# A graph layer and a routed feed-forward: where block 1's rows are kept, when the third layer's weights are loaded, and how far ahead rows are scattered

**Profiler page.** The page is one execution under the profiler, slowest core; times in us unless marked ns, Lnnn a source line. Parts: engine busy times, 40 slices in busy tenths (PEclk is TensorE's granted clock), DMA queues, the critical chain, the costliest instruction groups (busy, mean ns, idle before and its releaser), DMA issues. The chain is left out here.

```text
span 2625.2 us, 63699 instructions
## 1 busy us (share of the span) xinstructions
PE 2067.7 (79%) x16848; PEld 1585.0 (60%) x16849; DVE 1712.3 (65%) x5628; ACT 1043.2 (40%) x3237; POOL 1785.9 (68%) x1823
## 2 busy tenths in 40 slices
PE   5547777777788778788888888888888877778886
PEld 4435555555556556566666666666666656667665
DVE  5546556566666666676777777777888886655332
ACT  3523233233333333333334344444565444544443
POOL 1067777777777777777777777777776555665654
PEclk9768888888888888898999899999999998988998
DMA  4573433434333344443443444443443365554544
GB/s 160 169 190 107 110 107 108 108 107 109 108 108 109 108 108 109 108 109 108 108 109 108 109 109 108 109 109 108 124 121 93 87 172 135 118 107 109 104 88 57
DMA packets 163840, 298.00 MB, mean 114 GB/s; under 512 B 40896, under 2 KB 102558, under 8 KB 163680
## 3 DMA queue, kind: packets, MB, share of 16 engines
q0 software_dynamic: 96384, 238.69, 36.0%
q1 hardware_dynamic: 53760, 52.01, 6.6%
q10 hardware_dynamic: 13568, 5.85, 0.8%
HBM read 250.47 MB, written 47.53 MB: 114 GB/s over the span
## 5 line engine op out<-in xcount | busy, mean ns | idle before, releaser
L804 POOL DMA_INDIRECT arena<-node_rows,column_data x1568 | 1490.4, 951 | 538.9 <-issue 474.7
L1253 PE MATMUL bank<-arena 128*128 128x260 f32 x3904 | 1058.6, 419 | 2.6 <-DVE arena L1821 2.6
L1253 PEld LDWEIGHTS bank<-arena 128*128 128x128 f32 x3904 | 784.6, 210 | 207.1 <-DVE arena L1821 87.5
L1821 DVE SCALAR_TENSOR_TENSOR arena<-bank,arena 128x512 f32<-128x512 f32 x976 | 664.2, 683 | 1.1 <-issue 1.0
L1788 DVE TENSOR_TENSOR_SCAN scan_ring<-flag_ring,bank 32x128 f32<-32x128 f32 x244 | 99.1, 406 | 449.4 <-PE bank L1304 434.4
L1776 DVE TENSOR_TENSOR arena<-bank,col_ring 128x512 f32<-128x512 f32 x488 | 325.8, 668 | 17.2 <-ACT col_ring L926 17.2
L1035 ACT ACTIVATE arena<-bank 128x1024 bf16<-128x1024 bf16 x244 | 249.8, 1024 | 219.4 <-PE bank L1278 219.4
L1028 ACT ACTIVATE acc<-acc,keep x976 | 260.5, 338 | 174.0 <-DVE acc L1862 103.0
L939 ACT ACTIVATE score_ring<-arena 128x32 f32 x244 | 63.0, 258 | 581.6 <-SPq L664 482.7
L836 POOL DMA_INDIRECT out_dram<-arena x108 | 170.8, 1581 | 157.7 <-DVE arena L1979 91.2
L1278 PE MATMUL bank<-ident_b,arena 128*128 128x128 bf16 x1952 | 211.5, 237 | 83.4 <-DVE arena L1776 80.2
(11 more groups left out here) (278 smaller groups left out, 2135.9 us busy)
## 6 DMA issues: line engine op xcount, KB each, us to landing
arena<-node_rows,column_data POOLq DMA_INDIRECT x1568
arena<-slot_rows SPq DMA_DIRECT2D x54, 260.0 KB, 3.1
node_rows<-acc SPq DMA_DIRECT2D x7, 910.0 KB, 10.2
arena<-in_x SPq DMA_DIRECT2D x7, 768.0 KB, 4.8
out_dram<-acc SPq DMA_DIRECT2D x7, 768.0 KB
ew<-in_L_ffn_expert_w SPq DMA_DIRECT2D x18, 256.0 KB
flag_rows<-ew SPq DMA_DIRECT2D x8, 512.0 KB, 8.2
flag_ring<-flag_rows ACTq DMA_DIRECT2D x244, 16.0 KB
```

The source lines that it names most:

```text
L804: pool.indirect_dma_start(raw(g % SLOTS)[:, j * ROW:(j + 1) * ROW], None, node_rows, bass.IndirectOffsetOnAxis(ap=idx_tab[:, g * TILES + j ...
L1253: last = pe.matmul(bank[6 + v % 2][:, 0:ROW], onehot32(v)[:, j * P:(j + 1) * P], weighted(v)[:, j * ROW:(j + 1) * ROW], start=(j == 0), st ...
L1821: dve.scalar_tensor_tensor(parts[:, q, 0:HEAD_DIM], weight[:, q, :].to_broadcast([P, 2 * HEADS, HEAD_DIM]), CAP, rows[:, q, 0:HEAD_DIM], A ...
```

**Starting point.**

| | before |
|---|---|
| median of 3 runs | 2619.7 us |
| the profiled execution's own time | 2626.94 us |
| its span | 2625.2 us |
| TensorE busy / weight loads | 2067.7 us / 1585.0 us |
| VectorE / ScalarE / GpSimd busy | 1712.3 / 1043.2 / 1785.9 us |
| granted TensorE clock, mean | 0.901 |
| GpSimd, gathers of the edge phase (L804) | 1490.4 us in 1568 |
| GpSimd, adds into the output (L836) | 170.8 us in 108, idle before them 157.7 us |

**Task.**

```python
# x: (6250, 256); src, dst: (200000,), sorted by dst
x = x + gat(layernorm(x), src, dst)   # 4 heads of 64; softmax over a node's incoming edges and itself
x = x + ffn(layernorm(x))

def ffn(f):                           # E = 6 experts, TOP_K = 2
    rh = relu(f @ router_w1 + router_b1)
    p = softmax(rh @ router_w2 + router_b2)
    top_w, top_i = top_k(p, 2);  g = softmax(top_w)
    h1 = relu(einsum('bsd,edh->bseh', f, expert_w1) + expert_b1)
    h2 = relu(einsum('bseh,ehf->bsef', h1, expert_w2) + expert_b2)
    o  = einsum('bsef,efo->bseo', h2, expert_w3) + expert_b3
    return sum(take(o, top_i) * g)    # only the two chosen experts count
```

**Modification.**

- Block 1's normalised rows get a place of their own, `ew3[:, 0:YN]`, where x's rows stood while blocks 0 to 2 were routed; they are written one window a step in steps 231 to 237. Block 2's are written in steps 242 and 243 instead of 244 and 245. The two windows of the router and their transposes move behind that place.
- The third layer's weights, which fill the whole of `ew3`, are loaded behind tile 2's load instead of ahead of the first tile; only TensorE's first third-layer product waits for them.
- Blocks 4, 5 and 6 begin their routing two tiles sooner (tiles 2, 9, 16 for 4, 11, 18).
- GpSimd scatters all 14 pieces of block 2 before tile 0 (before: 8, and two before each of tiles 1 to 3), three pieces before each of tiles 6 to 10, then two per tile. The last piece of block 3, 4, 5, 6 and of the spares stands before tile 10, 17, 24, 31, 37 (before: 12, 19, 26, 33, 39).
- The ring of output tiles `og` has four places for three.

```diff
@@ -66,7 +66,7 @@
 LAST_STAGE, SPACING = 11, 7
-RING = 8
+RING, OG = 8, 4
 assert UNROLL * 34 == NG + NW - 1 - 40
@@ -84,7 +84,9 @@
-AGAIN_AT = {STEPS - 2: (1, range(0, 3)), STEPS - 1: (1, range(3, BW)), STEPS: (2, range(0, 3)), STEPS + 1: (2, range(3, BW))}
+X_LEFT = LAST_LOOPED + ROUTE_SPACING * (ROUTED_FIRST - 1) + 5
+AGAIN_AT = {X_LEFT + 2 + t: (1, (t,)) for t in range(BW)}
+AGAIN_AT.update({STEPS - 2: (2, range(0, 4)), STEPS - 1: (2, range(4, BW))})
 SCALED_AT = {1: (0, 1), 2: (2, 3), 3: (4,), 4: (5, 6)}
@@ -107,7 +109,7 @@
 def first_tile_of(b):
-    return SPACING * (b - ROUTED_FIRST) - 3
+    return -3 if b == ROUTED_FIRST else SPACING * (b - ROUTED_FIRST) - 5
@@ -451,12 +453,12 @@
         YN = BW * RW
-        yn = [column_data[:, LIST * 2 * TILES - YN:LIST * 2 * TILES]] + [raw((NG + i) % SLOTS)[:, 0:YN] for i in range(3)]
+        yn = [column_data[:, LIST * 2 * TILES - YN:LIST * 2 * TILES]] + [ew3[:, 0:YN]] + [raw((NG + i) % SLOTS)[:, 0:YN] for i in range(3)]
         at = [raw_at + 3 * RAW]
...
         def yn_of(b):
-            return 0 if b == 0 else 1 + (b - 1) % 3
+            return b if b < 2 else 2 + (b - 2) % 3
@@ -470,14 +472,14 @@
         xt, h1t, h2t, gated_bias = ([late(2 * TT) for _ in (0, 1)] for _ in range(4))
-        og = [late(2 * TT) for _ in range(3)]
+        og = [late(2 * TT) for _ in range(OG)]
         gate_of = [late(2) for _ in range(RING)]
...
         xrow = ew3[:, 0:BW * DIM]
-        ywin = [ew3[:, BW * DIM + i * DIM:BW * DIM + (i + 1) * DIM] for i in (0, 1)]
-        ywin_t, rwin_t = ew3[:, BW * DIM + 2 * DIM:BW * DIM + 3 * DIM], ew3[:, BW * DIM + 3 * DIM:BW * DIM + 3 * DIM + P]
+        ywin = [ew3[:, YN + i * DIM:YN + (i + 1) * DIM] for i in (0, 1)]
+        ywin_t, rwin_t = ew3[:, YN + 2 * DIM:YN + 3 * DIM], ew3[:, YN + 3 * DIM:YN + 3 * DIM + P]
@@ -570,7 +572,7 @@
             sem(n) for n in ("moe_consts", "moe_step", "sums_set", "both_set", "rank_ps", "pos_set"))
-        scattered, lists_set, xg_in = sems("scattered", 4), sem("lists_set"), sems("xg_in", 2)
+        scattered, lists_set, xg_in = sems("scattered", 5), sem("lists_set"), sems("xg_in", 2)
         r_sum, r_scaled, r_ps, r_set, logits_read, ranks_read, x_added, yn_again, yn_named = (
@@ -683,9 +685,7 @@
-            sp.wait_ge(p3_lg_ps, ROUTED_FIRST)
             sp.wait_ge(sums_set, ROUTED_FIRST * BW)
-            load_experts(ew3, e_w3)
@@ -707,7 +707,7 @@
                 sp.wait_ge(lists_set, i + 1)
-                for place in range(4):
+                for place in range(5):
                     if uses_of(place, AFTER[i]):
@@ -725,6 +725,10 @@
                 sp.dma_start(xg[j % 2], slot_rows[bass.ds(row, TT), :].rearrange("(p s) d -> p (s d)", s=2)).then_inc(xg_in[j % 2], 16)
+                if j == TILES_AT[1]:
+
+                    sp.wait_ge(p3_lg_ps, ROUTED_FIRST)
+                    load_experts(ew3, e_w3)
@@ -811,7 +815,8 @@
                         pool.wait_ge(yn_again, b * BW)
-                        pool.wait_ge(yn_named, b)
+                    if b == ROUTED_FIRST - 1:
+                        pool.wait_ge(yn_named, 1)
                 for n in which:
@@ -834,26 +839,26 @@
                     pool.indirect_dma_start(out, bass.IndirectOffsetOnAxis(ap=name_of[j % RING][:, s:s + 1], axis=0),
-                                            og[j % 3][:, s * DIM:(s + 1) * DIM], None, compute_op=ALU.add).then_inc(joined, 16)
+                                            og[j % OG][:, s * DIM:(s + 1) * DIM], None, compute_op=ALU.add).then_inc(joined, 16)
...
-            def pairs_at(j):
-
-                if j == 0:
-                    return range(0, 4)
-                if j < 4:
-                    return range(j + 3, j + 4)
-                return range(j + 1, j + 2) if j >= 6 else ()
+            ROWS = (NB - 2) * 2 * BW + SPARE_WINDOWS * EXPERTS
+
+            def rows_until(j):
+
+                if j < 6:
+                    return 2 * BW
+                return min(2 * BW + 3 * (j - 5), 4 * BW) if j <= 10 else min(4 * BW + 2 * (j - 10), ROWS)
...
             for j in range(NT):
-                for at in pairs_at(j):
-                    b, n = 2 + at // BW, 2 * (at % BW)
+                for at in range(rows_until(j - 1) if j else 0, rows_until(j)):
+                    b, n = 2 + at // (2 * BW), at % (2 * BW)
                     if b < NB:
-                        scatter_rows(b, range(n, n + 2))
-                    elif 2 * (at - (NB - 2) * BW) < SPARE_WINDOWS * EXPERTS:
-                        scatter_spares(range(2 * (at - (NB - 2) * BW), 2 * (at - (NB - 2) * BW) + 2))
+                        scatter_rows(b, (n,))
+                    else:
+                        scatter_spares((at - (NB - 2) * 2 * BW,))
                 add_tile(j)
@@ -1001,7 +1006,10 @@
                     b, windows = AGAIN_AT[k]
-                    act.wait_ge(msg_set, 4 * (NG - SLOTS + b + NW - 1))
+                    if b == 1:
+                        act.wait_ge(sums_set, ROUTED_FIRST * BW)
+                    else:
+                        act.wait_ge(msg_set, 4 * (NG - SLOTS + 1 + NW - 1))
                     for t in windows:
@@ -1051,7 +1059,6 @@
-            act.wait_ge(weights_in, 16 * N_WEIGHTS)
             act.wait_ge(added, STEPS)
@@ -1312,7 +1319,6 @@
-            pe.wait_ge(weights_in, 16 * N_WEIGHTS)
@@ -1397,6 +1403,8 @@
                         pe.wait_ge(lists_set, TILES_AT.index(j) + 1)
+                    if j == 0:
+                        pe.wait_ge(weights_in, 16 * N_WEIGHTS)
                     e = pe.value_load(expert_list[0:1, j:j + 1], min_val=0, max_val=EXPERTS - 1)
@@ -1642,7 +1650,9 @@
                                            fake_at, ALU.add))
-                if b == 0 or b >= ROUTED_FIRST:
+                if b == 1:
+                    dve.wait_ge(sums_set, ROUTED_FIRST * BW)
+                if b != ROUTED_FIRST - 1:
                     link(name_rows(b))
@@ -1862,14 +1872,10 @@
                     route_dve(k)
-                    if k == STEPS:
-                        dve.wait_ge(msg_set, 4 * (NG - SLOTS + 1 + NW - 1))
-                        name_rows(1).then_inc(yn_named, 1)
...
-            dve.wait_ge(weights_in, 16 * N_WEIGHTS)
             dve.wait_ge(added, STEPS)
@@ -1972,11 +1978,11 @@
                     dve.wait_ge(bias_set, 2 * j + 2)
-                    if j >= 3:
-                        dve.wait_ge(joined, 32 * (j - 2))
+                    if j >= OG:
+                        dve.wait_ge(joined, 32 * (j - OG + 1))
                     for s in range(2):
                         part = slice(s * DIM, (s + 1) * DIM)
-                        dve.scalar_tensor_tensor(og[j % 3][:, part], bank[6 + j % 2][:, part], gate_of[j % RING][:, s:s + 1], gated_bias[j % 2][:, part],
+                        dve.scalar_tensor_tensor(og[j % OG][:, part], bank[6 + j % 2][:, part], gate_of[j % RING][:, s:s + 1], gated_bias[j % 2][:, part],
                                                  ALU.mult, ALU.add).then_inc(og_set, 1)
```

**Effect.** The edit saved 1.3% of the run time.

The changed kernel takes 2587.57 us (median of 4 runs, 2582.14 to 2591.1) against 2621.3 us of the kernel before in the same runs: ratio 0.987, 95% interval 0.9849 to 0.9892, so about 34 us faster. The profiled execution is the slowest of the four (2591.1 us, span 2589.3 us), so about 3.5 us of its span are not the change's.

A forecast was written before the change was run, and what follows sets the result against it. Behind the edge phase, GpSimd's adds of 54 expert tiles were taken to set the end: 350 us unhindered, 426 taken, the rest waits. Terms -41 - 7 + 5 - 4 + 1 = -46 us gave 2574 us, range 2558 to 2595.

The forecast's parts named there:

- Five waits, -41 us: Before tiles 13, 20, 27, 34, 40: waits vanish with scatters two tiles sooner, 5 x 8.7 less usual gaps, -41 us.
- a latency of 16.5 us: From a block's last scatter's transfer (2412.16) to the add (2428.68): 16.5 us, which three tiles' adds (19.5 us) hide.
- The start, -7 us: Start of the expert tiles: block 1 follows block 0 at once, tile 2 loads about 10 us sooner; first add -7 us.
- the +1 us foretold for ScalarE's extra rows in the edge phase: Edge phase, before the expert tiles: extra ScalarE rows cost +1 us.
- Three scatters before a tile, +5 us: Tiles 6 to 10: three scatters before each make these about 1 us longer each, +5 us.
- Bursts and the fourth buffer, -4 us: VectorE's burst per block moves two tiles and stays in part; fourth buffer and fuller pipeline hide some, -4 us.

**Why the prediction was right in its range and wrong in two of its terms.**

Forecast were 2574 us (2558 to 2595), 46 us less than before; measured were 2587.57 us, 34 us less. The main cause of the measured 34 us is the order of the scatters and the routing two tiles sooner that it needs. Before, GpSimd stood 8 to 9 us for VectorE's output before tiles 13, 20, 27 and 34 and 11.7 us before tile 40 (3 of them the usual wait for a landing), because TensorE stood for the load of a stage's first tile, and that load for a block's last scatter. With only routing and order changed in the old kernel the ratio was 0.9868; with only these two put back in the new one it was 0.9991, and the waits were back at 8.3 and 8.9 us before tiles 13 and 27. The steps to these five tiles (from the first add of the tile before to their own) took 74.0 us together before and 34.3 us after.

- **Five waits, -41 us.** That these waits go when a block's last scatter comes two tiles sooner was right: -39.7 us.
- **Why two tiles are needed.** The prediction hid a latency of 16.5 us, from the last scatter to the add that needs it, behind three adds of 6.5 us. That it is hidden by adds was right; its size was read where TensorE's clock had fallen to 0.60 behind the wait itself, and two hidden layers took 5.78 us instead of 3.46. With the scatters one tile sooner instead of two, the five steps already took 34.9 us, and the kernel took 2597.59 us, 6 to 8 us more than two kernels with the full order on the same chip. That time went in waits before other tiles (5.60 us before tile 9, 6.75 us before tile 25), so the second tile was worth something, but not as the latency had it.
- **The start, -7 us.** This step failed: block 1 scattered at once and tile 2 loaded 10 us sooner were to bring the first add 7 us nearer. Tile 0's add came 39.5 us after the edge phase's end instead of 41.3, and 39.7 us with only the order and the routing put back, so the start is worth less than 2 us. The prediction counted tile 2's earlier load and saw VectorE only as the maker of its weights. In fact ScalarE stood 8.95 us for the variances of block 3 in front of the copy that TensorE needed to turn tile 2, and it had stood 8.78 us for them before: behind that wait the load could give only 2.3 us. With VectorE's bias addition (2.0 us) left out the add came after 36.6 us. The later load of the third layer's weights was not what it waited for. TensorE got tile 0's rows only 11.4 us after the edge phase's end, 8.1 us of it in their load, which stands behind x's next block in SyncE's queue; no run tried to shorten that. Another 2.9 us of the profiled difference is an edge phase that ended sooner, but that end lay anywhere between 2152.6 and 2158.7 us in the eight profiled kernels without following the changes; it is luck, and the +1 us foretold for ScalarE's extra rows in the edge phase can't be told from it.
- **Three scatters before a tile, +5 us.** Oversized here: the steps to tiles 6 to 10 took 39.7 us instead of 38.7. Those to tiles 7 to 10 took 4.0 us more, and that to tile 6 3.1 us less, because GpSimd had stood 4.6 us for a landing there, and the scatters now fill that. The price was not the scatters' alone: the steps to tiles 6 and 7 took 7.5 and 7.6 us, as foretold, those to tiles 8 and 9 took 9.5 and 8.7 us, as VectorE's long operations held up GpSimd's issues (3.24 and 2.41 us for an add's issue of 1.6). With only order and routing changed the five steps took 42.8 us, 4.1 more than before.
- **Bursts and the fourth buffer, -4 us.** This is the step that failed most: in the profiled execution the 43 other steps took 8.4 us more. The prediction expected a fuller pipeline to hide VectorE's bursts (its work for a later block). But at least one of the five waits had itself been hiding a burst: block 6's two lists (10 us of VectorE) were done while TensorE's product for tile 27 was still to come, 2.2 us before it, and so cost nothing within the 9.0 us wait before that tile. With the lists two tiles sooner and the wait gone, they held tile 25's output, and GpSimd stood 4.3 us where it had stood 0.7, a step 3.7 us longer. With the lists in two iterations it stood 1.25 us. The burst of sums that held GpSimd 5.6 us before tile 11 holds it as long before tile 16 now: 2 us less of VectorE made that step 1.8 us shorter, but as one wait went where the other came, it adds nothing to the 8.4. The fourth buffer did nothing that can be measured: with three the ratio was 0.9863. The rest, 2.7 us in the steps to tiles 35 to 39 and 3.6 us in those to tiles 41 to 46, was not tested. The latter took 6.3 to 6.9 us nearly throughout in the other kernels, and with only order and routing changed the 43 steps took just 3.1 us more than before, with three output tiles 2.7. So 3 us is nearer to what came back in general, and 5 of the 8.4 are this one execution.

The two misses lie on the same side: in the profiled execution the start was 5 and the bursts 12 us too hopeful. The scatters' smaller price (4 us) and the edge phase that happened to end sooner (2.9 us) gave part of it back. That makes 36 us in the profiled execution (34 by the medians) where 46 were forecast, inside the range but near its upper end. That the time lies inside is in part luck: the start and the bursts went another way than the forecast had them, and a wait that happened to stand before tile 6 paid for part of the scatters. The waits left in the changed kernel (timeline of GpSimd, tiles 16 and 18):

```profile
2319.51 1.72 POOL L841 DMA_INDIRECT out_dram<-arena  x1 [5.61 <-DVE arena L1985]
...
2337.69 1.60 POOL L841 DMA_INDIRECT out_dram<-arena  x1 [5.34 <-issue]
```

The first is of the size of the wait before tile 11 in the kernel before (5.6 us), where block 5's sums stood: the burst was moved, not shortened. The second began with tile 18's output made (VectorE at 2332.01) and the last add issued at 2328.19 not yet landed, while block 6 was being stored (issued at 2327.33 and 2327.81); a landing of about 9 us beside a store would fill it, but no run separates that.

**What to carry to other kernels.**

When a wait on one engine is taken away, look in the same stretch for what the other engines did during it: what ran in its shadow, here 10 us of small list operations, comes into the open, and nearly 4 of the 40 us gained went back at one tile that way. A buffer more in the ring is not a gain by itself; the order in which work is issued decided all of this change that could be measured, and three buffers did as well as four. A step that is loaded sooner gains only as far as the next thing it waits for: look for the second wait beside the first (here it ended the gain after 2.3 us). A latency read behind a wait can be a slow one, as here, where TensorE's clock had fallen to 0.60 and 3.46 us had become 5.78; take it from a stretch without the wait.

**What the runs showed of the hardware.**

Issuing an indirect add mostly took GpSimd 1.54 to 1.61 us, but up to twice as long where it began within a VectorE operation over 128x1792 words with both inputs in SBUF. The timeline of the changed kernel, VectorE and GpSimd together:

```profile
2195.68 2.02 DVE L1887 TENSOR_TENSOR acc<-acc,rsum 128x1792 f32<-128x1792 f32 x1
2196.00 3.15 POOL L841 DMA_INDIRECT out_dram<-arena  x1 [0.30 <-issue]
...
2197.74 2.02 DVE L1889 TENSOR_TENSOR acc<-acc,gbias 128x1792 f32<-128x1792 f32 x1
...
2248.61 2.02 DVE L1887 TENSOR_TENSOR acc<-acc,rsum 128x1792 f32<-128x1792 f32 x1
2248.87 3.24 POOL L841 DMA_INDIRECT out_dram<-arena  x1 [0.30 <-issue]
```

The first issue began 1.70 us ahead of the end of the VectorE operation and took 1.6 us more than usual, the second 1.76 us ahead and 1.7 us more. With the bias addition left out one began 0.85 us ahead of that end and took 2.31 us, 0.8 us more. GpSimd's scatters show the same: one that began 1.44 us ahead of such an end in the kernel before took 2.28 us instead of 0.96. In these rows GpSimd stands until the VectorE operation that was there first is over, and then issues at its usual pace; VectorE's own 2.02 us did not grow when it came second (2197.74). The Trainium skill, "SBUF — State Buffer", section "Who interferes with whom", says that a VectorE instruction with two SBUF inputs contends with a GpSimd instruction that reads SBUF; by that rule, the trace agrees, here with GpSimd issuing an indirect DMA.

An add's landing, counted from the start of its issue and usually 3.7 to 3.9 us, took 8.68 us at 2217.82 in the changed kernel, while x's next block was loaded and a finished one was stored from SyncE's queue (issued from 2217.76 to 2223.28). That landing is the 7.89 us before tile 4 there. That load and store slowed it is only suggested by their time; no run moved them.
